# One more step of lag in the first node stage of a two-layer graph network, and scatters paced differently

## What was changed

ScalarE copies the turned tile two steps after it was normalised, not one; TensorE's product comes after three steps, not two, the evacuation after four, not three, the store and the batch-norm sums after five, not four. The scatters by source wait for the one-hot column sixteen later, not eight, and those of the last take for the `y` of tiles 87 to 94. The last two of each five scatters by target wait for the odd tile.

```diff
--- before.py
+++ after.py
@@ -760,8 +760,11 @@
                                        zero[:, 0:2 * width].rearrange("p (r d) -> p r d", r=2)).then_inc(zeroed, 16)
                     pool.wait_ge(zeroed, 64)
                     for k in range(WIDTH):
-                        if k % per_pair == 0 and k > 0:
-                            pool.wait_ge(hn_ready[0], k // per_pair)
+                        pair, c = divmod(k, per_pair)
+                        if c == 0 and pair > 0:
+                            pool.wait_ge(hn_ready[0], pair)
+                        if c == per_tile:
+                            pool.wait_ge(hn_ready[1], pair + 1)
                         nc.gpsimd.indirect_dma_start(out=dst_slots, out_offset=bass.IndirectOffsetOnAxis(ap=dst_goal[:, k:k + 1], axis=0),
                                                      in_=dst_word[:, k:k + 1], in_offset=None,
                                                      bounds_check=SLOT_WORDS - 1, oob_is_err=False).then_inc(dst_put, 16)
@@ -770,12 +773,12 @@
                 @block.scalar
                 def _(act):
                     def step(at):
+                        if at(5) is not None:
+                            i, u = at(5)
+                            act.wait_ge(h1_ready[u], i + 1)
+                            act.dma_start(h1_table[bass.ds((i * 2 + u) * P, P), :], h1[u][:, :, :].rearrange("p k c -> p (k c)")).then_inc(h1_stored[u], 16)
                         if at(4) is not None:
                             i, u = at(4)
-                            act.wait_ge(h1_ready[u], i + 1)
-                            act.dma_start(h1_table[bass.ds((i * 2 + u) * P, P), :], h1[u][:, :, :].rearrange("p k c -> p (k c)")).then_inc(h1_stored[u], 16)
-                        if at(3) is not None:
-                            i, u = at(3)
                             act.wait_ge(product_ready[u], i + 1)
                             act.wait_ge(h1_stored[u], 16 * i)
                             act.wait_ge(h1_counted[u], i)
@@ -783,8 +786,8 @@
                                 last = nc.scalar.activation(h1[u][:, oc, :], h1_ps[:, oc * TILE:(oc + 1) * TILE],
                                                             ACT.Identity, bias=bn_in[:, 0, oc:oc + 1])
                             last.then_inc(h1_ready[u], 1)
-                        if at(1) is not None:
-                            i, u = at(1)
+                        if at(2) is not None:
+                            i, u = at(2)
                             act.wait_ge(turned[u], i + 1)
                             act.wait_ge(product_ready[u], i)
                             for kc in range(KC):
@@ -802,7 +805,7 @@
                                                             bias=shift[u][:, j:j + 1], scale=rstd[u][:, j:j + 1])
                             last.then_inc(hn_ready[u], 1)
 
-                    over_tiles(act, plan, 4, step)
+                    over_tiles(act, plan, 5, step)
                     for u in two:
                         act.wait_ge(h1_stored[u], 16 * (NT // 2))
 
@@ -826,8 +829,8 @@
                                     last = nc.tensor.transpose(turn_ps[u][:, kc * TILE + j * P:kc * TILE + (j + 1) * P],
                                                                hn[u][:, j, kc * P:(kc + 1) * P], ident[:, :])
                             last.then_inc(turned[u], 1)
-                        if at(2) is not None:
-                            i, u = at(2)
+                        if at(3) is not None:
+                            i, u = at(3)
                             pe.wait_ge(ht_ready[u], i + 1)
                             pe.wait_ge(h1_ready[1 - u], i + u)
                             for oc in range(KC):
@@ -851,7 +854,7 @@
                         last = nc.tensor.matmul(turn_ps[u][:, 0:NT * ROWS], nothing, lane[:, 0:NT * ROWS], start=False, stop=True)
                     last.then_inc(all_used, 1)
                     pe.wait_ge(all_taken, 2)
-                    over_tiles(pe, plan, 2, step)
+                    over_tiles(pe, plan, 3, step)
 
                 @block.vector
                 def _(dve):
@@ -880,8 +883,8 @@
                             one_hots(i, u)
                             row_scales(v, dve, moments[u], std[u], rstd[u], shift[u],
                                        std_ready[u], rstd_ready[u], shift_ready[u], i)
-                        if at(4) is not None:
-                            i, u = at(4)
+                        if at(5) is not None:
+                            i, u = at(5)
                             t2 = i * 2 + u
                             hold(dve, h1_ready[u], i + 1)
                             for oc in range(KC):
@@ -922,7 +925,7 @@
                     v.tensor_scalar(all_degree[:, :], turn_ps[0][:, 0:NT * ROWS], uneven[:, 0:1], None, ALU.mult).then_inc(all_taken, 1)
                     v.tensor_scalar(n_self[:, :], turn_ps[1][:, 0:NT * ROWS], uneven[:, 0:1], even[:, 0:1], ALU.mult, ALU.add).then_inc(all_taken, 1)
 
-                    over_tiles(dve, plan, 4, step)
+                    over_tiles(dve, plan, 5, step)
                     for u in two:
                         dve.wait_ge(hot_used[u], sum(columns_of(i, u)[1] > 0 for i in range(NT // 2)))
                     v.tensor_scalar(dinv[:, :], hist_ps[:, 0:NT * ROWS], 1.0, even[:, 0:1], ALU.add, ALU.mult).then_inc(hist_taken, 1)
@@ -1297,7 +1300,7 @@
                 def _(pool):
                     beside, after, takes = load_takes(pool)
 
-                    def put_by_src(i, h, beside):
+                    def put_by_src(i, h, wait):
 
                         hold(pool, src_goals_ready, i * 2 + (h + 1))
                         hold_past(pool, src_put[h], i * 16 * SLOTS)
@@ -1306,17 +1309,25 @@
                         pool.tensor_copy(staged_word[h][:, :], src_word[:, at]).then_inc(src_staged, 1)
                         hold(pool, src_staged, i * 2 + (h + 1))
                         for k in range(SLOTS):
-                            if beside:
-                                hold(pool, hot_ready_s, i * TAKEN + ((h + 1) * SLOTS + k + 1))
+                            wait(i, h * SLOTS + k)
                             nc.gpsimd.indirect_dma_start(out=src_slots, out_offset=bass.IndirectOffsetOnAxis(ap=staged_goal[h][:, k:k + 1], axis=0),
                                                          in_=staged_word[h][:, k:k + 1], in_offset=None,
                                                          bounds_check=SLOT_WORDS - 1, oob_is_err=False).then_inc(src_put[h], 16)
 
-                    put_by_src(0, 0, True)
+                    def a_turn_later(i, m):
+
+                        hold(pool, hot_ready_s, i * TAKEN + (TAKEN + m + 1))
+
+                    def by_the_last_tiles(i, m):
+
+                        turn, u = divmod(NT - TAKEN // 2 - 3 + m // 2, 2)
+                        pool.wait_ge(y_ready[u], turn + 1)
+
                     with pool.Fori(1, takes) as i:
-                        put_by_src(i + -1, 1, True)
-                        put_by_src(i, 0, True)
-                    put_by_src(takes + -1, 1, False)
+                        for h in halves:
+                            put_by_src(i + -1, h, a_turn_later)
+                    for h in halves:
+                        put_by_src(takes + -1, h, by_the_last_tiles)
                     for h in halves:
                         hold(pool, src_put[h], takes * 16 * SLOTS)
                     pool.sem_inc(slots_written, 1)
```

## The computation

```python
h = jnp.maximum(_layernorm(x), 0.0)                 # first node stage: normalise, relu
h = h @ w1.T + b1                                   # first node stage: transposes, product, evacuation
h = (h - mean(h, 0)) * rsqrt(var(h, 0) + EPS) * gamma + beta   # sums of the first stage
h = relu(h) @ w2.T + b2                             # second node stage (w2 and w_gcn mixed)
xw = h @ w_gcn.T
deg = segment_sum(ones, dst, n); norm = deg**-.5[src] * deg**-.5[dst]
x = x + segment_sum(xw[src] * norm[:, None], dst, n) + b_gcn
h = jnp.maximum(_layernorm(x), 0.0)
q, k, v = h @ Wq + bq, h @ Wk + bk, h @ Wv + bv
s = einsum("edh,edh->eh", q[src] * SCALE, k[dst])   # softmax over the edges of each src
x = x + segment_sum(softmax(s, by=src) * v[dst], src, n) @ Wo + bo
```

## Where the time went without the edit

| what | value |
|---|---|
| time, median of 3 (lowest to highest) | 3787.46 us (3783.85 to 3792.45) |
| profiled execution: time, span | 3789.36 us, 3787.6 us |
| busy over the span: PE, DVE, ACT, POOL | 85%, 77%, 70%, 52% |
| first stage's products on PE (L835), busy | 361.4 us |
| its evacuations (L783), copies (L791) and normalising (L801) on ACT, busy | 123.1, 106.4, 203.3 us |
| scatters by target (L765), by source (L1311), busy on POOL | 234.0, 224.1 us |
| ACT in 300 to 600 us, copies L791 waiting for "remote" | 34.1 us in 22 waits, longest 1.6 us |

### Profiler output for the unedited kernel

One profiled execution on the slowest core, in us unless ns is written; L12 is line 12 of the kernel. 1 busy time (PEld: TensorE's weight loads), 2 busy tenths in 40 slices (PEclk: granted clock), 3 DMA queues, 4 the chain that ended last, 5 costly groups with the idle time before them and its releaser, 6 DMA issues. The chain is left out here.

```text
span 3787.6 us, 82681 instructions
## 1 busy us (share of the span) xinstructions
PE 3229.2 (85%) x20978; PEld 2594.6 (69%) x20978; DVE 2909.2 (77%) x7768; ACT 2641.4 (70%) x7851; POOL 1955.1 (52%) x1649
## 2 busy tenths in 40 slices
PE   0488888688888717999999999992999999999999
PEld 0244444366666606888888888882889999999998
DVE  7777777666666245888888888884888888898896
ACT  0377777577777906777777777751888888888886
POOL 0244444144344046777777777753555555555552
PEclk6699999899999958999999999995999999999999
DMA  1254555376677816888888888864666666666663
GB/s 31 86 182 178 178 177 183 137 260 249 241 262 259 319 56 225 302 309 305 305 308 299 309 305 302 313 244 141 212 226 235 225 227 230 232 234 227 224 233 121
DMA packets 335120, 861.23 MB, mean 227 GB/s; under 512 B 97962, under 2 KB 152401, under 8 KB 322506
## 3 DMA queue, kind: packets, MB, share of 16 engines
q1 hardware_dynamic: 241082, 678.75, 50.0%
q0 software_dynamic: 65744, 78.93, 6.9%
q10 hardware_dynamic: 28224, 102.77, 6.7%
HBM read 521.95 MB, written 416.51 MB: 248 GB/s over the span
## 5 line engine op out<-in xcount | busy, mean ns | idle before, releaser
L2145 ACT ACTIVATE e_mine<-e_mine,e_attention 128x32 f32<-128x32 f32 x3136 | 684.2, 310 | 19.1 <-DVE e_attention L2283 16.2
L1694 PE MATMUL c_qkv_ps<-w_qkv_hi,c_ht_hi 128*128 128x256 f16 x2352 | 642.1, 273 | 24.1 <-DVE c_q L1715 14.1
L1694 PE MATMUL c_qkv_ps<-w_qkv_lo,c_ht_hi 128*128 128x256 f16 x2352 | 641.1, 273 | 0.0
L1694 PE MATMUL c_qkv_ps<-w_qkv_hi,c_ht_lo 128*128 128x256 f16 x2352 | 641.1, 273 | 0.0
L2100 POOL DMA_INDIRECT e_kv<-kv_table,e_near x392 | 422.0, 1076 | 128.8 <-issue 100.0
L1590 POOL DMA_INDIRECT c_got<-y_table,c_near x392 | 396.2, 1011 | 109.1 <-issue 96.0
L2092 POOL TENSOR_TENSOR e_kv<-e_kv,e_part_of 128x1024 f32<-128x1024 f32 x98 | 188.6, 1924 | 437.1 <-DVE e_part_of L2306 437.1
L765 POOL DMA_INDIRECT dst_slots<-dst_word,dst_goal x240 | 234.0, 975 | 318.0 <-ACT a_hn L801 246.3
L1098 PE MATMUL mix_ps<-w_mix,hb 128*128 128x256 f32 x1568 | 373.8, 394 | 26.9 <-ACT hb L1067 26.6
L2160 PE MATMUL e_out_ps<-w_out,e_mean_t 128*128 128x256 f32 x1568 | 392.8, 380 | 0.0
L835 PE MATMUL a_h_ps<-a_ht,w_t 128*128 128x512 f32 x784 | 361.4, 604 | 28.6 <-ACT h L783 12.9
(11 more groups left out here) (423 smaller groups left out, 8087.5 us busy)
## 6 DMA issues: line engine op xcount, KB each, us to landing
kv_table<-c_kv SPq DMA_DIRECT2D x98, 1024.0 KB
h_table<-h ACTq DMA_DIRECT2D x98, 512.0 KB
h<-h_table SPq DMA_DIRECT2D x98, 512.0 KB
y_table<-y_out ACTq DMA_DIRECT2D x98, 512.0 KB
agg_table<-agg_out SPq DMA_DIRECT2D x98, 512.0 KB
c_agg<-agg_table SPq DMA_DIRECT2D x98, 512.0 KB
x_table<-c_x SPq DMA_DIRECT2D x98, 512.0 KB
q_table<-c_q SPq DMA_DIRECT2D x98, 512.0 KB
```

What stands on the lines that cost most here:

```text
L1694: last = nc.tensor.matmul(into[:, j * D:(j + 1) * D], h[u][:, kc, j * P:(j + 1) * P], wt[:, kc, n * D:(n + 1) * D], start=m == 0, stop=m = ...
L2145: last = nc.scalar.activation(of_head, of_head, ACT.Copy, scale=attention[u][:, j, h, 0:1])
```

## Measured

The edit saved 3.3% of the run time.

The kernel takes 3661.4 us after the change (median of 8, 3657.62 to 3670.69) against 3786.54 us before (median of 8, 3777.88 to 3797.68): 125 us faster, a ratio of 0.9669 with a 95% interval of 0.9652 to 0.9685. The prediction had 3793 us and a range down to 3750 us.

What follows compares the result with a forecast made beforehand. It took ScalarE to set the first node stage's pace, with no gain in the loop; 3787.5 us plus 3 for that stage and 3 for the second stage's end gave 3793 us, range 3750 to 3803.

Steps and rivals of the forecast that it cites:

- ScalarE sets the pace in the first stage, with a hole of 1.53 to 1.56 us in every pair: First node stage: ScalarE, not TensorE, sets the 11.75 us per pair; its one large hole precedes every second copy.
- The hole is ScalarE's own instruction stream, once per turn of the loop; the lag gives slack to an engine that isn't short of time; gain in the loop none: First node stage: the hole isn't a wait for TensorE, so a pair stays at 11.75 us; with the drain, net about +3 us.
- the strongest way to the other side: First node stage: the hole waits for the transposes and goes with the later copy; about 55 us left, giving 3735 us.
- The pacing of the target scatters costs nothing: Scatters by target: their new pacing was claimed to add no time.
- In the second stage the later scatters matter at the end alone, net +3 us: Second stage's end: four halves left, some 11 us more on GpSimd, mostly taken back; net about +3 us.
- One more drain step, 5.12 us: End of first node stage: one more step, 3.67 us of product plus 1.45 us until its evacuation is over.

## Review

### Why the prediction was wrong

The main cause of the 125 us: long back-to-back runs of GpSimd's indirect scatters hold up the other engines' work, and the change takes that cost away in two places by two different means. In the second node stage the source scatters go out one to three at a time instead of six to eight; with the new pacing alone that stage fell from 659.98 to 588.81 us and the kernel took 3717.69 us, 72 us less than before. Put back into runs of eight at the same late place, the scatters lengthened the stage to 763.92 us, so the length of the runs counts, and lateness by itself brings nothing; early scatters one by one were not run. In the first node stage the copy out of PSUM stopped waiting for transposes that end late in a run of five scatters; with the extra step of lag alone the kernel took 3733.34 us, 56 us less. By TensorE's rows some 44 of the second stage's 71 us are idle time that went, and some 27 are the same work done faster, at a mean granted clock of 0.932 of full in that stage against 0.903 before: the holes had cost clock as well. The two parts add up to 128 us, against 125 us for the whole.

Point by point:

- *ScalarE sets the pace in the first stage, with a hole of 1.53 to 1.56 us in every pair*: right. A pair took 11.75 us with the hole and takes 10.38 us without it.
- *The hole is ScalarE's own instruction stream, once per turn of the loop; the lag gives slack to an engine that isn't short of time; gain in the loop none*: wrong, and this is the step that failed first. I reasoned that the transposes had ended at about 505.05 us by the profile, before the copy could start, so that the copy at 506.79 could not be waiting for them. But an end in a TensorE row is a modelled end, and no row shows when ScalarE can see the signal. The Trainium skill, page "Perfetto Trace Analysis", section "Summary: the profiler window per engine type", says the same of TensorE: the end that is reported is an estimate, and the time in which a semaphore spreads isn't in the profile. The rows agree that this end doesn't tell when a copy can start: with ScalarE's loop written out, two copies, behind transposes of 1.06 us each by their rows, began 1.33 and 2.78 us after the transposes had started. The runs decide the rest. With one step more between transposes and copy, and the scatters paced as before, ScalarE's holes put down to "remote" between 185 and 640 us went from 35 to one, and that one isn't ahead of a copy. With only the scatters paced anew, and ScalarE's program untouched, 37 such holes stood ahead of the copy of the other tile, so they do not belong to one place of ScalarE's own stream. With the lags of before and the scatters in runs of three and two they also went to one, and the kernel took 3732.31 us. What the prediction named as the strongest way to the other side, holes that wait for the transposes and vanish with the lag, at 3735 us, is what the lag alone measured.
- My first theory after the result kept the loop edge: an engine held at its jump while scatters run. A rule behind it stands in the Trainium skill, page "Runtime: NRT & Kernel Launch", section "Instruction fetch mechanics": a taken branch whose target isn't at hand forces a fetch and stalls the engine. The runs here do not show that as the cause of these holes: with ScalarE's loop written out 14 of them remained, all ahead of the copy, and with the lag alone ScalarE passed its loop edge in mid-run unhindered.
- *The pacing of the target scatters costs nothing*: right, and alone it brings nothing either: the first stage ended at 730.40 us with it, at 729.67 us without. The runs of five stay; they only start after the other tile.
- *In the second stage the later scatters matter at the end alone, net +3 us*: wrong. The end was right in kind (63.2 us became 70.1 us from the break's end to the next stage), but the step missed the stage's body, where 71 us lay. I read GpSimd as off the critical path there, because it waited for VectorE most of the time, and looked only at when its last scatter lands. VectorE's 71.0 us and ScalarE's 43.5 us of "remote" stand in that stage's groups by line; I had not put their times beside GpSimd's runs.
- *One more drain step, 5.12 us*: right in size; the last normalised tile's start to the aggregation went from 18.75 us (710.92 to 729.67) to 23.88 us (650.89 to 674.77). The gain in the loop, 1.37 us a pair over some 45 pairs, is 62 us; with the drain taken off that is about 57 us, near the 54.9 us measured.

What stays open is what on the chip the scatters hold. A copy that waited for transposes started at about 4.4 us of a run of five waited 1.5 to 1.65 us in nearly every turn of the kernel before, but with ScalarE's loop written out mostly 0.15 to 0.25 us. In runs of eight SyncE's DMA issue, VectorE and ScalarE came back within one microsecond of each other. Not every signal in a run of five is late: with the extra lag alone, 40 products of TensorE that waited for ScalarE's evacuation, over 5.9 us into such a run, started 0.15 us after its end. Late signals, instructions that come late and a queue that GpSimd's DMAs fill all stay possible; no run separated them.

### What to carry to other kernels

When several engines have idle time that the profile can't attribute, lay the ends of those holes beside the runs of GpSimd's indirect DMAs: here nearly all of them ended 1.0 to 1.2 us after a run of five in the first stage, and 1.6 to 1.9 us after a run of eight in the second, and that named the suspect where no releaser did. It is no fixed sign: in the second stage of the kernel before many ended within a run of six or seven or at its last scatter. Only changing the runs alone showed the cause. Pace such scatters by something that comes once per scatter, so that one to three go out together, even if GpSimd has plenty of idle time and seems to be on nobody's path. Where a run can't be broken up, put a step of the software pipeline between a producer and a consumer whose hand-over falls into it, and don't take the modelled end of a matmul as proof that the consumer could have started.

### What the runs showed of the hardware that was not expected

- The scatters are of 128 words each, 0.97 us apiece with 0.30 us between in a run. With the source scatters put back into runs of eight, all other engines stood still from 6.4 us into one such run, and behind each of 22 of them VectorE and ScalarE went on only 1.6 to 1.9 us after the run's end. In runs of six of the kernel before, VectorE's and ScalarE's idle time before an operation put down to "remote" began as early as 3.6 us into the run.
- In runs of five of the first stage the hold showed at one hand-over, from transposes that end in the last scatter to ScalarE's copy, about 1.5 us each. The 43 runs of five that the whole change still has between 185 and 640 us show no hole: no copy waits there for transposes of its own step, and ScalarE's evacuations, 4.7 us into the run, waited 0.2 us for their products. Runs of one to three showed no hole in the second stage between 700 and 1100 us.
- TensorE stood still for some 6 us around the end of each of these 22 runs of eight, and its granted clock fell to 0.50 of full (1.2 GHz) for 3 to 7 us, the greater part of them after it was at work again. Of the 174.6 us that this second stage took longer than the changed one's, some 52 are the same work of TensorE done slower.
- The same 224 source scatters made the second stage 589 us in runs nearly all of one to three, 660 us (641 to 678 in four kernels) mostly in runs of six to eight, and 764 us in runs of eight. Only the first and the last of these differ in the runs alone; in the middle one the scatters also come eight columns earlier.
